# State-space mixer and routed experts: chunk sums formed turned, and the output weights' products moved into the walk

### What is the reference?

```python
def attn(x, W_in, b_in, W_gate, b_gate, W_out, b_out, A, Bm, C, D):
    u = x @ W_in + b_in
    gate = sigmoid(x @ W_gate + b_gate)
    def step(h, u_t):                 # over time
        h = h @ A + u_t @ Bm
        return h, h
    hs = scan(step, 0, u)
    y = einsum('btn,dn->btd', hs, C) + einsum('btn,dn->btd', u, D)
    return (y * gate) @ W_out + b_out

def ffn(x, router_w, expert_fc, expert_proj):
    expert = argmax(softmax(x @ router_w.T))
    h = square(relu(x @ expert_fc[e]))       # for the chosen expert e
    return h @ expert_proj[e].T

x = x + attn(layernorm(x), ...)   # x: 2 x 2048 x 256, state 64
x = x + ffn(layernorm(x), ...)    # 8 experts, hidden size 1024
```

### What does the change do?

The matmul that adds a step's u to the chunk sums has its operands swapped: `chunk_w` is now the stationary one and `mix` the moving one, so the sums arrive as 64 x 256 instead of two times 128 x 64. Their copy into `sums_t` and the two transposes through the identity are gone, and the semaphore counts of the scan with them; VectorE copies the sums straight into `carry`. The products of the output weights (`ycat`, and the router's columns) are issued after step 9 of the walk, into a bank of their own, and ScalarE's copies of them after its step 12. GpSimd splits `w_ext` ahead of the router's terms. VectorE builds `b_out_m` after step 7. TensorE's loop over steps 8 to 13 is unrolled. Two lines that declare `sums_t` and `s_ecp`, both dropped, are left out here.

```diff
--- before.py
+++ after.py
@@ -285,6 +283,9 @@
         PIECES = 4
         PIECE = WC // PIECES
 
+        YCAT = bank67[:, 1, 0:D]
+        YROUTE = bank67[:, 1, D:D + (KC + 2) * NE]
+
         def wait_apart(engine, *waits):
 
 
@@ -394,6 +395,9 @@
 
 
             pool.wait_ge(s_ycs, 1)
+            pool.tensor_scalar(w_ext_h[:], w_ext[:], 1.0, 0.0, ALU.mult, ALU.add).then_inc(s_wx, 1)
+            pool.wait_ge(s_wx, 1)
+            pool.tensor_tensor(w_ext_l[:], w_ext[:], w_ext_h[:].bitcast(F32), ALU.subtract).then_inc(s_wx, 1)
             pool.wait_ge(s_rx, L)
             pool.tensor_tensor(by_block(router_term[:]), all_e(neg_mean[:]), all_rows(sums_r[:, 0, :]),
                                ALU.mult).then_inc(s_rp, 1)
@@ -402,10 +406,6 @@
             pool.tensor_tensor(ROUTER, ROUTER, by_block(router_term[:]), ALU.subtract).then_inc(s_rp, 1)
             pool.wait_ge(s_rp, 3)
             pool.tensor_tensor(ROUTER, ROUTER, all_rows(sums_r[:, 1, :]), ALU.add).then_inc(s_rp, 1)
-
-            pool.tensor_scalar(w_ext_h[:], w_ext[:], 1.0, 0.0, ALU.mult, ALU.add).then_inc(s_wx, 1)
-            pool.wait_ge(s_wx, 1)
-            pool.tensor_tensor(w_ext_l[:], w_ext[:], w_ext_h[:].bitcast(F32), ALU.subtract).then_inc(s_wx, 1)
 
             def low_y(i, par, free):
 
@@ -573,16 +573,18 @@
                     carry_powers(i)
                 if i == 5:
                     std1(1)
-            with act.Fori(4, L // 2 - 1) as q:
+            with act.Fori(4, L // 2 - 2) as q:
                 for par in range(2):
                     block_a(q * 2 + par, par, True)
+            block_a(L - 4, 0, True)
+            act.wait_ge(s_yc, 1)
+            act.copy(w_ext[:, :, D:D + NE], YROUTE[:, 0:KC * NE].rearrange("p (m e) -> p m e", e=NE))
+            act.copy(sums_r[:], YROUTE[:, KC * NE:(KC + 2) * NE].rearrange("p (n e) -> p n e", e=NE))
+            act.copy(ycat[:], YCAT).then_inc(s_ycs, 1)
+            block_a(L - 3, 1, True)
             block_a(L - 2, 0, True)
             block_a(L - 1, 1, True, more=False)
 
-            act.wait_ge(s_yc, 1)
-            act.copy(w_ext[:, :, D:D + NE], bank[3][:, D:D + KC * NE].rearrange("p (m e) -> p m e", e=NE))
-            act.copy(sums_r[:], bank[3][:, D + KC * NE:D + (KC + 2) * NE].rearrange("p (n e) -> p n e", e=NE))
-            act.copy(ycat[:], bank[3][:, 0:D]).then_inc(s_ycs, 1)
 
             def block_b(i, par, upto=4 * L):
 
@@ -766,50 +768,38 @@
                 for b in range(NB):
                     pe.transpose(bank[5][:, b * NE:(b + 1) * NE],
                                  mix[0:NE, par, b * NJ:(b + 1) * NJ], ident[0:NE, 0:NE])
-                for b in range(NB):
-                    last = pe.matmul(bank67[:, b, 0:S], mix[:, par, b * NJ:(b + 1) * NJ],
-                                     chunk_w[:, bass.ds(i, 1), :].rearrange("p o s -> p (o s)"),
-                                     start=(nth == 0), stop=(nth == L - 1))
-                last.then_inc(s_e, 1)
+                pe.matmul(bank67[0:S, 0, 0:BC], chunk_w[:, i, :], mix[:, par, :],
+                          start=(i == 0), stop=(i == L - 1)).then_inc(s_e, 1)
 
             pe.wait_ge(s_split, 4)
             turn_a(0, 0, False)
             turn_a(1, 1, False)
             pe.wait_ge(s_pcp, 5)
             pe.wait_ge(s_const, 10)
-            for i in range(8):
-                if i:
+            def output_weights():
+
+                pe.wait_ge(s_wl, NWL)
+                pe.wait_ge(s_bm, 1)
+                router = [w_mix_s[:, k, 0:NE] for k in range(KC)]
+                one(YCAT, ab_t_s[:], cd_t_s[:])
+                stationary = [[w_out_t_s[:, k, m * P:(m + 1) * P] for k in range(KC)] for m in range(KC)]
+                stationary += [[ones[:]] * KC, [b_out_m[:, k, :] for k in range(KC)]]
+                for n, lhs in enumerate(stationary):
+                    for k in range(KC):
+                        last = pe.matmul(YROUTE[:, n * NE:(n + 1) * NE], lhs[k], router[k],
+                                         start=(k == 0), stop=(k == KC - 1))
+                last.then_inc(s_yc, 1)
+
+            for i in range(L):
+                if 0 < i < L - 1:
                     turn_a(i + 1, (i + 1) % 2, True)
                 block_a(i, i % 2, i)
                 if i < 6:
                     carry_powers(i)
-            with pe.Fori(4, L // 2 - 1) as q:
-                for par in range(2):
-                    i = q * 2 + par
-                    turn_a(i + 1, 1 - par, True)
-                    block_a(i, par, 7)
-            turn_a(L - 1, 1, True)
-            block_a(L - 2, 0, L - 2)
-            block_a(L - 1, 1, L - 1)
-
-
-            pe.wait_ge(s_wl, NWL)
-            pe.wait_ge(s_gs, L)
-            pe.wait_ge(s_bm, 1)
-            router = [w_mix_s[:, k, 0:NE] for k in range(KC)]
-            one(bank[3][:, 0:D], ab_t_s[:], cd_t_s[:])
-            stationary = [[w_out_t_s[:, k, m * P:(m + 1) * P] for k in range(KC)] for m in range(KC)]
-            stationary += [[ones[:]] * KC, [b_out_m[:, k, :] for k in range(KC)]]
-            for n, lhs in enumerate(stationary):
-                for k in range(KC):
-                    last = pe.matmul(bank[3][:, D + n * NE:D + (n + 1) * NE], lhs[k], router[k],
-                                     start=(k == 0), stop=(k == KC - 1))
-            last.then_inc(s_yc, 1)
-
-
-            pe.wait_ge(s_ecp, 1)
-            for b in range(NB):
-                pe.transpose(bank[b][0:S, 0:NJ], sums_t[:, b, :], ident[:]).then_inc(s_cmm, 1)
+                if i == 9:
+                    output_weights()
+
+
             for r in range(4):
                 terms = range(1, 4 if r < 3 else 2)
                 for b in range(NB):
@@ -825,6 +815,7 @@
                 live = lambda lo, hi: upto == 4 * L or lo <= upto < hi
                 if live(0, L - 1):
                     if upto == 0:
+                        pe.wait_ge(s_gs, L)
                         pe.wait_ge(s_ccp, 5 * NB)
                     else:
                         pe.wait_ge(s_hs, i)
@@ -1013,6 +1004,9 @@
                     variance(1)
                 elif i == 6:
                     inverse(1)
+            for k in range(KC):
+                last = dve.tensor_scalar(b_out_m[:, k, :], ones[:], bias_s[:, 1 + KC + k:2 + KC + k], None, ALU.mult)
+            last.then_inc(s_bm, 1)
             with dve.Fori(4, L // 2 - 1) as q:
                 for par in range(2):
                     i = q * 2 + par
@@ -1024,19 +1018,14 @@
             place_u(L - 3, 1)
             low1(L - 1, 1)
             place_u(L - 2, 0)
-            for k in range(KC):
-                last = dve.tensor_scalar(b_out_m[:, k, :], ones[:], bias_s[:, 1 + KC + k:2 + KC + k], None, ALU.mult)
-            last.then_inc(s_bm, 1)
             place_u(L - 1, 1)
 
 
             dve.memset(hu[0:S, 0, 0:1], 0.0)
             dve.memset(hu[0:S, 0, NJ:NJ + 1], 0.0)
             dve.wait_ge(s_e, L)
-            dve.tensor_copy(sums_t[:], bank67[:, :, 0:S]).then_inc(s_ecp, 1)
             for b in range(NB):
-                dve.wait_ge(s_cmm, b + 1)
-                dve.tensor_copy(carry[:, 0, b, :], bank[b][0:S, 0:NJ]).then_inc(s_ccp, 1)
+                dve.tensor_copy(carry[:, 0, b, :], bank67[0:S, 0, b * NJ:(b + 1) * NJ]).then_inc(s_ccp, 1)
             for r in range(4):
                 for b in range(NB):
                     near = carry[:, r % 2, b, :]
@@ -1050,7 +1039,7 @@
                         dst = hu[0:S, 0, b * NJ + 1:(b + 1) * NJ]
                         near = near[:, 0:NJ - 1]
                         dve.tensor_copy(dst[:, 0:far], near[:, 0:far])
-                    dve.wait_ge(s_cmm, (r + 1) * NB + b + 1)
+                    dve.wait_ge(s_cmm, r * NB + b + 1)
                     width = near.shape[1]
                     dve.tensor_tensor(dst[:, far:width], bank[b][0:S, far:width], near[:, far:width],
                                       ALU.add).then_inc(s_ccp, 1)
```

More of the change, by code:

```diff
@@ L157, in ssm_moe_kernel @@
         rstd = sb("rstd", [P, L, NB])
-        sums_t = sb("sums_t", [P, NB, S])
         carry = mix[0:S, :, :].rearrange("p n (b j) -> p n b j", b=NB)
@@ L210, in ssm_moe_kernel @@
         s_e = sem("s_e")
-        s_ecp = sem("s_ecp")
         s_cmm = sem("s_cmm")
```

### Where does the old version spend its time?

How to read it: one execution, slowest core, us unless ns; L and a number is a source line. 1 busy time by engine, 2 the same in 40 slices (tenths; PEclk the granted TensorE clock), 3 DMA queues, 4 the chain that set the end, 5 groups by cost and what they waited for, 6 DMA issues and landing times.

```text
span 438.7 us, 8930 instructions
## 1 busy us (share of the span) xinstructions
PE 387.5 (88%) x2901; PEld 359.7 (82%) x2902; DVE 263.8 (60%) x534; ACT 212.2 (48%) x409; POOL 235.6 (54%) x247
## 2 busy tenths in 40 slices
PE   4699999999999138699999999999999999999980
PEld 2398999867777128699999899999999899999980
DVE  2777574236778873365666665765666766576660
ACT  2265765214444200565655847545655844664440
POOL 3283666314344146656873777753773783676331
PEclk9999999769999755899999999999999999999996
DMA  7930000000211720134331143341341152102111
GB/s 222 364 131 2 1 0 1 1 1 0 81 46 73 266 125 12 39 120 146 130 137 44 29 162 115 120 156 37 130 140 39 36 194 85 31 25 61 32 39 22
DMA packets 13727, 37.28 MB, mean 85 GB/s; under 512 B 2572, under 2 KB 8079, under 8 KB 11664
## 3 DMA queue, kind: packets, MB, share of 16 engines
q1 hardware_dynamic: 9648, 26.90, 17.1%
q0 software_dynamic: 4064, 10.20, 8.2%
HBM read 28.53 MB, written 9.60 MB: 87 GB/s over the span
## 4 chain that ended last, share of the span: by engine, by line
PE 72%; issue 8%; DVE 6%; ACT 6%; POOL 3%; DMA 2%; DVEq 1%; SPq 0%; POOLq 0%; ACTq 0%
PE bank L692 20%; PE bank L693 18%; PE bank L694 18%; PE bank L697 6%; ACT wh L637 3%; PE bank L890 2%; DVE gate L1188 2%; ACT gate L645 2%; PE bank L770 2%; POOL wh L430 2%; PE bank L736 2%; PE bank L819 2%; DMA rows<-x_in_dram 1%; DVE bank L1201 1%; PE bank L767 1%
## 5 line engine op out<-in xcount | busy, mean ns | idle before, releaser
L692 PE MATMUL bank<-xe_h,wl 128*128 128x256 f32 x320 | 91.4, 286 | 2.8 <-DVE xe_l L1194 1.8
L692 PE MATMUL bank<-wh,hid_l 128*128 128x256 f32 x320 | 91.6, 286 | 0.0
L693 PE MATMUL bank<-xe_l,wh 128*128 128x256 f32 x320 | 90.7, 283 | 0.0
L694 PE MATMUL bank<-xe_h,wh 128*128 128x256 f32 x320 | 90.6, 283 | 0.0
L693 PE MATMUL bank<-wl,hid_h 128*128 128x256 f32 x320 | 89.8, 281 | 0.0
L694 PE MATMUL bank<-wh,hid_h 128*128 128x256 f32 x320 | 89.8, 281 | 0.0
L645 ACT ACTIVATE gate<-bank 128x512 f32<-128x512 f32 x80 | 47.6, 596 | 77.9 <-PE bank L694 77.1
L1201 DVE SCALAR_TENSOR_TENSOR bank<-bank,gate 128x512 f32<-128x512 f32 x80 | 55.9, 699 | 44.2 <-ACT gate L645 44.0
L382 POOL TENSOR_TENSOR wl<-wraw,wh 128x1024 fp32r<-128x1024 f32 x28 | 67.2, 2424 | 1.2 <-ACT wh L637 1.0
L692 PEld LDWEIGHTS bank<-xe_h,wl 128*128 128x128 f32 x320 | 61.7, 193 | 4.0 <-DVE xe_l L1194 2.0
L694 PEld LDWEIGHTS bank<-xe_h,wh 128*128 128x128 f32 x320 | 61.6, 193 | 0.0
(11 more groups left out here) (190 smaller groups left out, 722.5 us busy)
## 6 DMA issues: line engine op xcount, KB each, us to landing
wraw<-fc_dram SPq DMA_DIRECT2D x8, 1024.0 KB, 4.8
wraw<-proj_dram SPq DMA_DIRECT2D x8, 1024.0 KB, 5.1
x_rows<-rows SPq DMA_DIRECT2D x4, 1064.0 KB, 4.2
rows<-x_in_dram SPq DMA_DIRECT2D x8, 512.0 KB, 7.3
fetched<-x_rows,id_in POOLq DMA_INDIRECT x44, 2.9
out_dram<-gate,id_out POOLq DMA_INDIRECT x40
place_s<-place_dram SPq DMA_DIRECT2D x1, 264.0 KB, 6.4
w_gate_s<-w_gate_dram SPq DMA_DIRECT2D x1, 256.0 KB, 6.3
```

What stands on the lines that cost most here:

```text
L692: pe.matmul(dst, lhs[1], rhs[0], start=start, stop=False)
L693: pe.matmul(dst, lhs[0], rhs[1], start=False, stop=False)
L694: return pe.matmul(dst, lhs[0], rhs[0], start=False, stop=stop)
```

### What were the times without the change?

| | before |
|---|---|
| median of 3 runs | 442.35 us (439.51 to 443.19) |
| profiled execution, its time | 440.44 us |
| profiled execution, its span | 438.7 us |
| TensorE busy (matmuls) | 387.5 us, 88% |
| VectorE / ScalarE / GpSimd busy | 263.8 / 212.2 / 235.6 us |
| first walk's steps on the chain of waits | about 20.5 to 80.2 us |
| scan's matmuls on the chain of waits | 83.6 to 91.6 us |
| second walk on the chain of waits | 91.9 to 137 us |
| expert tiles | 180 us to the end |

### What did the forecast say?

TensorE was taken to bound the kernel where the change acts. Moved work, net about -0.7 us, and the clock, about -1.3 us, summed to -2.0 us: 440.5 us, 80% range 437.5 to 443.0.

### What happened to the run time?

Change in run time: -1.2%.

| | before | after |
|---|---|---|
| median | 442.0 us (439.51 to 443.19, 4 runs) | 435.76 us (435.43 to 436.53, 4 runs) |
| ratio | | 0.9881, 95% interval 0.9848 to 0.9914 |
| profiled execution, time and span | 440.44 and 438.7 us | 436.53 and 434.9 us |
| TensorE busy | 387.5 us | 384.4 us |

The kernel is 1.2% faster, and in a second measurement, with 8 executions, it took 437.58 us against 441.62 us for the kernel before, ratio 0.9904 (0.9871 to 0.9938).

The account below looks back on a forecast made before the run.

Parts of the forecast that it names:

- What bounds the kernel; moving saves nothing by itself: TensorE bounds the kernel where the change acts; products moved into the walk come back there, estimated at 2.3 us.
- What leaves the stretch between walk and scan: After the walk, products and transposes leave; the scan starts 0.4 us after the last sums instead of 3.4: 3.0 us less.
- The sums cost the same in a step: Inside the walk, a step's sums take 0.50 us of TensorE before and about 0.5 us as two 256-column instructions.
- The clock, "its first 2 us or so should run at full clock: about -1.3 us": In the scan, all at half clock before: dense work now runs up to it, so its start gains about 1.3 us.
- The way to the other side, that the same thin products lower the clock in mid-walk: Next 4 us of dense steps at half clock, +2 us or more, scan still low; with moved-in work, 443.5 us.

### Why was the prediction wrong?

**Main cause of the outcome.** The change keeps TensorE at its full clock through the scan and, in one of two profiled executions, through the second walk's start. In the kernel before the granted clock fell to half at 82.2 us, 1.2 us into 16 matmul instructions with 8 moving columns, and the scan's matmuls took 7.11 us; in the changed kernel it stayed at 1.00 and they took 3.82 us. From the scan's first matmul to the second walk's first matmul with output weights it was 14.20 us and became 9.34 us. Over all executions the mean clock was 0.947 or more in 12 of 12 of the changed kernel, in 7 of 61 of the kernel before.

**What bounds the kernel; moving saves nothing by itself: right.** The products took 2.31 us of the walk (61.44 to 63.75 us), where 2.3 had been estimated.

**What leaves the stretch between walk and scan: right.** 3.0 us were forecast, 3.07 measured (3.44 became 0.37 us).

**The sums cost the same in a step: wrong.** The prediction put both forms at 0.5 us. Two instructions with 256 columns hold the next transposes up for 0.58 us, four with 64 columns for 0.50, the transposes themselves hold up the next matmul for 0.41 instead of 0.36, and such steps follow each other at 3.52 instead of 3.40 us. Eight steps are longer in this way, so it was 0.98 us over the walk, where the prediction had nothing. The estimate took matmuls that follow others of their kind, at a quarter of 1.03 us each; here small transposes follow, whose first weight load had started 0.11 us ahead of its matmul, under the old, short matmuls, and no longer does. With the products left in the walk and the sums put back, the steps were at 3.40 us again.

**The clock, "its first 2 us or so should run at full clock: about -1.3 us": the step that failed.** The direction was right, the size and half of the cause were wrong. The prediction tied the clock to the place of the output weights' products alone, had it fall again about 2 us into the scan, and gave the turned sums no effect on it. Moving the products alone did what it describes: in a profiled execution of that kernel the clock fell 1.8 us into the scan, whose matmuls took 5.44 us, and the kernel took 440.96 us, with no gain clear of noise. With the sums turned too, the clock held for the scan's whole length, and the term was -4.86 us (-3.45 in the scan, -1.41 at the second walk's start) instead of -1.3. The 2 us were also misread: the first matmul with 8 columns stands at 81.00 us and the fall at 82.2 us, 1.2 us later; it is 1.9 us only from the product with 256 columns ahead of them, at 80.33 us. The sum as it should have stood is +2.31 + 0.98 - 3.07 - 4.86, or -4.64 us. The two profiled executions differ by -3.77 us, because in that of the changed kernel TensorE came to its full clock later at the walk's start, which cost 0.87 us and differs between executions of one kernel: in another of the changed kernel it was 0.22. The medians differ by 6.2 us in the first measurement and 4.0 in the second. In the first, the profiled execution of the kernel before, 440.44 us, was 1.6 us below its median and that of the changed kernel 0.8 us above; executions of the kernel before scatter from 437.1 to 443.5 us.

**The way to the other side, that the same thin products lower the clock in mid-walk: didn't happen.** The granted clock was 1.00 from 60 to 78 us in every profiled execution with the products in the walk. Between dense steps 2.3 us of them didn't lower it.

**What held the clock is shown by three changes of width or place.** Widening the products from 8 to 128 columns in the kernel before, and nothing else, took it to 438.03 us (ratio 0.9932) with a mean clock of 0.947 or more in 10 of 10 executions. Moving the products into the walk without turning the sums left 5 of 22 executions at such a clock and no measurable gain (0.9978 and 0.9999). With that kernel's sum matmuls widened from 64 to 128 columns, work that nobody uses, 12 of 12 reached it and the kernel took 437.94 us, ratio 0.9923, against 440.22 us thin on the same chip. Turning the sums without moving the products gave 0.9974; its 3 of 10 executions that reached 0.947 include the profiled one, and there the clock fell inside the scan, 5.1 us after the walk's last sums. So neither part alone moves the time clear of noise, and together they give 1.0 to 1.2%. The transposes that the change leaves out play no part that these runs can show: with an equal copy and two transposes added back the changed kernel took 437.07 us, against 437.58 us without them, and all 6 executions had a mean clock of 0.951 or more. What stays open is where in the kernel the clock fell in executions without a profile, and whether the columns of the last step's sums alone would do.

The Trainium skill, "TensorE: Matmul & The Clock Gate", Part 1 (The HAM clock gate), says that the monitor behind the clock runs on its own time and doesn't start afresh with the kernel, so that the transition's place varies between runs. By that rule a single trace's delay before the fall can't be carried to another schedule. The traces agree: of two profiled executions of the kernel with the products moved alone, one lost the clock at 85.0 us, 2.8 us after the walk's last sums, and the other kept it through the scan. In the kernel before the fall came 2.1 us after the last sums, with the sums turned alone 5.1 us after them. The same part has this monitor set one of two values only, and in these traces too a window reads 1.00 or 0.50 but for those in which it changes.

### What carries over to other kernels?

Where a dense stretch of TensorE is followed by a chain of small dependent matmuls, look at the granted clock of the chain before counting its instructions: here the clock was worth 4.9 us and the rearranged work itself cost 0.2. Thin matmuls just ahead of such a chain can cost more than their own time; move them in among dense ones, or try them wider, which here gained 0.7% with useless columns. And judge a change of this size over ten executions or more and list their clocks: two profiles of one kernel here had the fall in the scan and not at all.

### What did the runs show of the hardware?

**The busy share didn't tell what the clock would do.** TensorE is busy for the whole 16 us of the walk both with the thin sums, in the execution that lost the clock in the scan, and with the wide ones:

```profile
62.00:78.00 16.00, 16.00 (x134) 15.39 (x134) 6.80 (x17) 9.11 (x25) 9.04 (x12) 1.00 0.01 2
62.00:78.00 16.00, 16.00 (x133) 15.39 (x134) 7.79 (x16) 8.29 (x23) 8.90 (x11) 1.00 0.01 2
```

Yet the mean clock was 0.947 or more in 5 of 22 executions with the thin sums and in 12 of 12 with the wide ones. Nor was TensorE idle ahead of the fall in the kernel before: from 81 to 82.2 us it is busy throughout, and the only gap on its chain since 80 us is 0.17 us.

**The clock column can be blind at the start.** In every kernel's windows the granted clock is 1.00 from 20 to 30 us, but the matmuls of the first walk step are 0.21 us apart on the chain and later ones of the same lines 0.12 us. In the kernel before:

```profile
24.09 0.21 PE bank L692
24.30 0.13 PE bank L693
```

in the changed kernel:

```profile
24.62 0.21 PE bank L696
...
27.57 0.12 PE bank L695
```

and in the kernel before with wide products:

```profile
30.07 0.21 PE bank L694
...
30.45 0.12 PE bank L693
```

The spacing shows the half clock where the column doesn't, and it shows that the full clock comes at 24.3 us in one execution and at about 30.3 in another, though up to there the two kernels have the same work in the walk. The mean granted clock of an execution doesn't count that time either: the last of these has a mean of 0.951 but took 440.26 us, the longest of its kernel, whose median is 438.03.

**A small copy can wait out a large instruction of another engine.** With the wide products the scan ran at full clock, and GpSimd's split of the output weights, which in that kernel comes after the router's terms, fell on it. Its timeline:

```profile
89.65 1.29 POOL L408 TENSOR_TENSOR w_ext_l<-w_ext,w_ext_h 128x528 fp32r<-128x528 f32 x1
89.69 1.28 DVE L1048 COPY mix<-mix 64x16 f32<-64x16 f32 x1
```

The same copy took 0.16 us in the kernel before, when GpSimd was idle:

```profile
89.02 0.16 DVE L1047 COPY mix<-mix 64x16 f32<-64x16 f32 x1
```

On the chain of the execution with the wide products it stands for 1.21 us. The Trainium skill, "SBUF — State Buffer", section "SBUF: two separate sides", calls what VectorE and GpSimd share an exclusive lock that is held for a whole instruction; the two durations, 1.29 and 1.28 us, and starts 0.04 us apart agree. The changed kernel splits the weights before the walk ends, and none of the scan's copies within SBUF takes over 0.34 us.
